# Attention and a two-of-eight expert layer: scatter buffers, load order, plan and side pieces rearranged

**Profile.** One profiled execution on the slowest core, in us unless ns is written; L12 is line 12 of the kernel. 1 busy time (PEld: TensorE's weight loads), 2 busy tenths in 40 slices (PEclk: granted clock), 3 DMA queues, 4 the chain that ended last, 5 costly groups with the idle time before them and its releaser, 6 DMA issues. The chain is left out here.

```text
span 1863.6 us, 33009 instructions; the slowest of 8 cores (1838.0 to 1863.6 us)
## 1 busy us (share of the span) xinstructions
PE 1493.5 (80%) x10402; PEld 844.6 (45%) x10402; DVE 692.2 (37%) x1928; ACT 802.4 (43%) x1096; POOL 407.0 (22%) x461
## 2 busy tenths in 40 slices
PE   3877887878888889898986057999999998788770
PEld 2333233322233212222222046899999996566550
DVE  3466566644444433333126523332333221000164
ACT  0144665676667678888970022111111112222223
POOL 1000011210110111111200333111002105777650
PEclk8889698988999978999986557999999999999995
DMA  8411011210110142001000453589997989785567
GB/s 147 68 23 23 2 36 39 58 30 18 29 30 12 40 69 52 30 18 63 13 1 29 91 135 102 99 147 150 158 157 120 157 135 236 144 150 109 129 187 248
DMA packets 88531, 162.29 MB, mean 87 GB/s; under 512 B 13177, under 2 KB 57993, under 8 KB 87984
## 3 DMA queue, kind: packets, MB, share of 16 engines
q0 software_dynamic: 38032, 108.08, 32.8%
q1 hardware_dynamic: 50336, 52.11, 9.2%
HBM read 206.35 MB, written 40.21 MB: 132 GB/s over the span
## 5 line engine op out<-in xcount | busy, mean ns | idle before, releaser
L645 ACT ACTIVATE PT<-pS 128x1024 bf16<-128x1024 f32 (+3 forms) x640 | 540.2, 904 | 230.9 <-PE pS L571 193.7
L1120 PE MATMUL pGU<-W,XT 128*128 x4524 | 552.0, 277 | 51.6 <-issue 47.7
L1120 PEld LDWEIGHTS pGU<-W,XT 128*128 128x128 bf16 x4524 | 435.0, 99 | 142.4 <-issue 88.9
L590 PE MATMUL pAV<-PT,Vs 128*128 128x512 bf16 (+3 forms) x1280 | 382.5, 379 | 81.6 <-DVEq L723 48.7
L571 PE MATMUL pS<-QZ,KT 64*128 64x512 bf16 (+3 forms) x1280 | 246.6, 379 | 31.1 <-ACT PT L645 28.6
L1200 ACT ACTIVATE sG<-pGU 128x512 bf16<-128x512 f32 x110 | 64.5, 587 | 340.8 <-PE pGU L1120 340.8
L571 PEld LDWEIGHTS pS<-QZ,KT 64*128 64x128 bf16 x1280 | 68.0, 94 | 290.5 <-issue 286.8
L590 PEld LDWEIGHTS pAV<-PT,Vs 128*128 128x128 bf16 x1280 | 85.5, 100 | 230.1 <-issue 209.7
L1235 DVE TENSOR_TENSOR hN<-sG,pGU 128x512 bf16<-128x512 bf16 x110 | 74.1, 673 | 277.6 <-ACT sG L1200 277.4
L1063 POOL DMA_INDIRECT ybuf<-ys,dest x156 | 155.1, 994 | 80.8 <-ACT ys L1215 44.0
L1215 ACT ACTIVATE ys<-pGU,wslot 128x256 bf16<-128x256 f32 x156 | 70.1, 474 | 198.8 <-PE pGU L1120 156.6
(11 more groups left out here) (182 smaller groups left out, 1261.5 us busy)
## 6 DMA issues: line engine op xcount, KB each, us to landing
W<-w_gu POOLq DMA_DIRECT2D x88, 512.0 KB, 16.4
W<-w_dn POOLq DMA_DIRECT2D x32, 512.0 KB
xtt<-xt POOLq DMA_DIRECT2D x16, 512.0 KB, 5.2
xqt<-xq SPq DMA_DIRECT2D x16, 512.0 KB, 4.3
out_q<-og SPq DMA_DIRECT2D x16, 512.0 KB, 3.3
hsp<-hT SPq DMA_DIRECT2D x63, 128.0 KB, 9.8
XT<-hsp SPq DMA_DIRECT2D x9, 896.0 KB, 30.1
xfd<-xsc SPq DMA_DIRECT2D x16, 256.0 KB, 2.1
```

Of the source, the lines that this page charges most:

```text
L590: te.matmul(pAV[i][:, q:512], Vf[:, c:c + 128], PT[n % NPT][:, i, q:512], start=(kc == 0), stop=(kc == 8 * g + 7)).then_inc(av, 1)
L645: s.activation(PT[n % NPT][:, :, q:512], pS[n % 2][:, :, q:512], AF.Exp, bias=0.0, scale=SCALE).then_inc(expd, 1)
L1120: return te.add_instruction(mybir.InstMatmult(name=nc.get_next_instruction_name(), start_tensor_calc=first, stop_tensor_calc=final, tile_s ...
```

**Old kernel.**

| what | value |
|---|---|
| time, median of 3 runs | 1866.28 us (1863.73 to 1952.07) |
| profiled execution: time, span of its slowest core | 1865.17 us, 1863.6 us |
| spans of the 8 cores | 1838.0 to 1863.6 us |
| granted TensorE clock of the cores | 0.889 to 0.899 |
| PE, PEld, DVE, ACT, POOL busy | 1493.5, 844.6, 692.2, 802.4, 407.0 us |
| DMA | 162.29 MB in 88531 packets, mean 87 GB/s |

**Task.**

```python
# x: 4 x 4096 x 1024, H = 16 heads, E = 8 experts, 1408 hidden units
def exterior(p1, p2):                       # 4-vectors -> normalised 6-vectors
    L = stack([p1[i]*p2[j] - p1[j]*p2[i] for i, j in PAIRS]); return L / norm(L)
L_q = exterior(x_bigram @ W1_q, x_bigram @ W2_q)
L_k = exterior(x @ W1_k, x @ W2_k)
a   = softmax(causal(einsum(L_q, L_k @ J6.T) * 6**-0.5))
x   = layernorm(x + (a @ (x @ W_v + b_v)) @ W_o + b_o)
w, e = top_k(softmax(x @ w_router), 2)      # weights divided by their sum
y   = sum over the two experts of w * ((silu(x @ w_gate[e]) * (x @ w_up[e])) @ w_down[e])
out = layernorm(x + y)
```

**Change tried.** Plan: its tiles move into a class used by both blocks; the count and the plan's VectorE operations run at the end of the first block, and GpSimd zeroes the row buffers there. W1's eight loads go one after every fourth gather. The down projection has 15 buffers for scattered items (four of them in XT's last slot); the smaller parts of a column's down weights come in one load each. In attention, a side piece is put on the step at which a new head pair's first product waits, `exterior` is split over two steps, and W0's loads avoid steps with other GpSimd work. In the last tiles a tile is normalised between the next one's two projection halves. The first wait for constants moves to `turn_kq`. The closing normalisation is reordered, with a third of ScalarE's columns given to VectorE.

```diff
 # side_table
+        pos = [lo + (hi - lo) * i // len(seq) for i in range(len(seq))]
+        starts = [step_no(g, p, 0) + LAG for p in range(8) if lo <= step_no(g, p, 0) + LAG < hi]
+        fixed = {}
         for i, x in enumerate(seq):
-            at_step[lo + (hi - lo) * i // len(seq)].append(x)
+            if x[0] == "kq" and starts:
+                b = min(starts, key=lambda s: abs(s - pos[i]))
+                if b not in fixed.values() and all(b > fixed[m] for m in fixed):
+                    fixed[i] = b
+        for b in starts:
+            if b not in fixed.values():
+                i = min((i for i in range(len(seq)) if i not in fixed), key=lambda m: abs(pos[m] - b))
+                if all((b > fixed[m]) == (i > m) for m in fixed):
+                    fixed[i] = b
+        for i, b in fixed.items():
+            pos = [min(s, b) if m < i else max(s, b) if m > i else b for m, s in enumerate(pos)]
+        for s, x in zip(pos, seq):
+            at_step[s].append(x)
 # after_table
-            at_step["rn"][min(n + 3, SIDE_STEP["turn", i, 0])].append(i)
-            at_step["lk"][min(n + 3, SIDE_STEP["turn", i, 0])].append(i)
+            at_step["ex"][n + 1].append(i)
+            at_step["rn"][min(n + 4, SIDE_STEP["turn", i, 0])].append(i)
+            at_step["lk"][min(n + 4, SIDE_STEP["turn", i, 0])].append(i)
+W0_AT = quiet_steps(W0_STEP, NE, 4)
 # phase_ab, GpSimd, after the steps
+            g.wait_ge(av, 2 * NSTEP)
+            for b in plan.xg:
+                g.memset(b[:], 0.0)
             for t in range(LATE, NSLOT):
                 send_rows(t)
 # phase_ab, TensorE
             def turn_kq(j, b):
+                te.wait_ge(consts, 32)
...
-            te.wait_ge(consts, 32)
             for x in FIRST:
...
             for x in FINAL:
                 side_work(x)
+            te.wait_ge(ranked, NSLOT)
+            te.matmul(pS[0][:, 0, 0:8], cst[:, 128:256], maccb[:], start=True, stop=True).then_inc(count, 1)
 # phase_ab, VectorE
                     v.tensor_tensor(outer[:, s], one, two, ALU.mult)
                 v.drain()
+
+            def exterior_rest(j):
                 Lb = L[j % 2]
...
+                for j in AFTER["ex"][n]:
+                    exterior_rest(j)
...
-                if kind == "xh":
+                if kind == "wo" and k and t > LATE:
+                    norm_rows(t - 1)
+                    split_late(t - 1)
+                if kind == "xh" and t == NSLOT - 1:
                     norm_rows(t)
                     split_late(t)
                 take_side(x)
+            v.wait_ge(count, 1)
+            v.tensor_copy(plan.n_t[:], pS[0][:, 0, 0:8])
...
 # phase_d
-    NY = 8
-    ys = [at("ys%d" % i, [128, 256], BF16, A_SG + 512 * i) for i in range(NY)]
+    NY = 15
+    ys = [at("ys%d" % i, [128, 256], BF16, A_SG + 512 * i if i < 8 else A_HT + 512 * (i - 7)) for i in range(11)]
+    ys += [XT[:, 8 + i // 2, 7, 256 * (i % 2):256 * (i % 2) + 256] for i in range(NY - 11)]
 # phase_d, GpSimd
             def load_down(q, e):
-                if q % 2 == 0:
-                    g.dma_start(out=WB[1][:, e, :], in_=wd_h[q][:, e, 0:2048]).then_inc(wd_in[0], 16)
+                g.dma_start(out=WB[1 - q % 2][:, e, :], in_=wd_h[q][:, e, 0:2048]).then_inc(wd_in[q % 2], 16)
+                if e == 0 and q % 2 == 0:
                     if q:
-                        g.dma_start(out=WE[:, e, :], in_=wd_h[q][:, e, 2048:2816]).then_inc(wd_in[0], 16)
-                else:
-                    g.dma_start(out=WB[0][:, e, :], in_=wd_h[q][:, e, 0:2048]).then_inc(wd_in[1], 16)
-                    g.dma_start(out=WF[:, e, :], in_=wd_h[q][:, e, 2048:2304]).then_inc(wd_in[1], 16)
-                    g.dma_start(out=XT[:, e, 7, :], in_=wd_h[q][:, e, 2304:2816]).then_inc(wd_in[1], 16)
+                        g.dma_start(out=WE[:], in_=wd_h[q][:, :, 2048:2816]).then_inc(wd_in[0], 16)
+                elif e == 0:
+                    g.dma_start(out=WF[:], in_=wd_h[q][:, :, 2048:2304]).then_inc(wd_in[1], 16)
+                    g.dma_start(out=XT[:, 0:NE, 7, :], in_=wd_h[q][:, :, 2304:2816]).then_inc(wd_in[1], 16)
...
-            load_gu(1)
-            g.wait_ge(planned, 1)
-            g.wait_ge(zeroed, 1)
             for i in range(NI):
...
+                if i % 4 == 3 and i // 4 < NE:
+                    g.dma_start(out=WB[1][:, i // 4, :], in_=wgu_h[1][:, i // 4, :]).then_inc(w_in[1], 16)
 # phase_d, ScalarE, closing normalisation
-                    s.activation(og[:, t, 0:768], R[:, t, :], AF.Identity, bias=lnv[:, t:t + 1],
+                    if t == 4 * b + 2 and b < 3:
+                        inverse_stds(b + 1)
+                    s.activation(og[:, t, 0:512], R[:, t, 0:512], AF.Identity, bias=lnv[:, t:t + 1],
                                  scale=rst[:, t:t + 1]).then_inc(out_s, 1)
 # phase_d, VectorE, closing normalisation
+                if b < 3:
+                    last_stats(b + 1)
                 for t in range(4 * b, 4 * b + 4):
+                    v.tensor_scalar(og[:, t, 512:768], R[:, t, 512:768], rst[:, t:t + 1], lnv[:, t:t + 1], ALU.mult, ALU.add)
                     v.tensor_scalar(og[:, t, 768:1024], tr[:, t, :], rst[:, t:t + 1], lnv[:, t:t + 1], ALU.mult, ALU.add)
```

More of the change, by code:

```diff
@@ L55, in quad_items, with __init__ @@
     return min(4, NI - 4 * j)
+class Plan:
+    def __init__(self, at):
+        o = A_HR
+        self.n_t = at("n_t", [128, NE], F32, o)
+        self.cmpk = at("cmpk", [128, NE, 16], F32, o + 64)
+        self.blk_t = at("blk_t", [128, NE], F32, o + 640)
+        self.cumt = at("cumt", [128, NE, NE], F32, o + 704)
+        self.cum = at("cum", [128, NE], F32, o + 960)
+        self.le = at("le", [128, NI, NE], F32, o + 1024)
+        self.lc = at("lc", [128, NI, NE], F32, o + 2304)
+        self.ei = at("ei", [128, NI], F32, o + 3584)
+        self.ce = at("ce", [128, NI], F32, o + 3744)
+        self.rk = at("rk", [128, NI], F32, o + 3904)
+        self.ni = at("ni", [128, NI], F32, o + 4064)
+        self.inv = at("inv", [128, NI], F32, o + 4224)
+        self.xrow = at("xrow", [128, NI], F32, o + 4384)
+        self.idx = at("idx", [128, NI], U32, o + 4544)
+        self.e7 = at("e7", [128, NI], F32, o + 4704)
+        self.adr = at("adr", [128, NI, 12], F32, o + 4864)
+        self.metas = at("metas", [128, NI, 4], F32, o + 6752)
+        self.hi = at("hi", [128, NI], F32, o + 7392)
+        self.t39 = at("t39", [128, NI], F32, o + 7552)
+        self.xg = [at("xg%d" % i, [128, XROW], BF16, A_W1 + 49152 + 2080 * i) for i in range(4)]
+        self.tab = at("tab", [128, NI, 12], I32, A_TAB)
 def build_program():
@@ L93, in build_program @@
         w0_in = (at("W0", [128, NE, 2048], BF16, A_W0), sem("w0"))
+        plan = Plan(at)
         with ExitStack() as st:
             phase_ab(nc, st, sem, at, xt_h, xq_h, kvalid_h, ident_h, tri_h, qsign_h, wkq_h, wv_h, bv_h, wo_h, bob_h, wr_h,
-                     ctab_h, xdisp_h, xfd_h, wgu_h, ident, ctab, cst, maccb, epsb, w0_in)
+                     ctab_h, xdisp_h, xfd_h, wgu_h, ident, ctab, cst, maccb, epsb, w0_in, plan)
         with ExitStack() as st:
             phase_d(nc, st, sem, at, wgu_h, wd_h, out_h, xdisp_h, xfd_h, hsp_h, ybuf_h,
-                    ident, ctab, cst, maccb, epsb, w0_in)
+                    ident, ctab, cst, maccb, epsb, w0_in, plan)
     return nc
@@ L126 @@
 LATE = 12
+QUIET = 8
 W0_STEP = step_base(NG - 1) + 8
@@ L190, in after_table @@
                "hl": [[] for _ in range(NSTEP)], "xb": [[] for _ in range(NSTEP)],
-               "re": [[] for _ in range(NSTEP)], "rp": [[] for _ in range(NSTEP)], "xq": [[] for _ in range(NSTEP)],
+               "re": [[] for _ in range(NSTEP)], "rp": [[] for _ in range(NSTEP)], "xq": [[] for _ in range(NSTEP)], "ex": [[] for _ in range(NSTEP)],
                "send": [[] for _ in range(NSTEP)]}
@@ L218, with quiet_steps @@
 AFTER = after_table()
+def quiet_steps(first, count, gap):
+    steps = []
+    n = first
+    while len(steps) < count:
+        if n >= NSTEP - 8 or not any(AFTER[k][m] for k in ("xb", "hl") for m in range(n, min(n + QUIET, NSTEP))):
+            steps.append(min(n, NSTEP - 1))
+            n += gap
+        else:
+            n += 1
+    return steps
+W0_AT = quiet_steps(W0_STEP, NE, 4)
 PAIR_END = {last_step(i) + LAG + 1: i for i in range(31)}
 def phase_ab(nc, st, sem, at, xt_h, xq_h, kvalid_h, ident_h, tri_h, qsign_h, wkq_h, wv_h, bv_h, wo_h, bob_h, wr_h,
-             ctab_h, xdisp_h, xfd_h, wgu_h, ident, ctab, cst, maccb, epsb, w0_in):
+             ctab_h, xdisp_h, xfd_h, wgu_h, ident, ctab, cst, maccb, epsb, w0_in, plan):
     sb = lambda *a: st.enter_context(nc.sbuf_tensor(*a))
@@ L299, in phase_ab @@
     ready = sem("ready")
+    count = sem("count")
     ones = sem("ones")
@@ L404, in _ @@
                     nxt += 1
[L405 to L410, removed]
                 for t in AFTER["xb"][n]:
@@ L416, in _ @@
                     send_rows(t)
```

(113 more changed lines are left out.)

1 line of the change is left out of this document (removed).

**Outcome.** Faster: a run takes 3.3% less time than it did.

The changed kernel takes 1805.94 us (median of 4 runs, 1803.05 to 1808.49) against 1866.28 us for the kernel before (median of 3 runs, 1863.73 to 1869.86). The ratio of the mean times is 0.9674 with a 95% interval of 0.9643 to 0.9705: faster by 3.3%. Its profiled execution took 1803.62 us, with a span of 1802.1 us on the slowest core, spans of 1782.2 to 1802.1 us, and granted TensorE clocks of 0.912 to 0.919. In some executions, with and without the change, one half of the chip takes longer; the comparisons leave these out (of the kernel before one of 1952.07 us, with which its median would be 1868.07 us), so that one time each is left of the kernels with the whole exterior product and with eight buffers.

What follows compares the result with a forecast made beforehand. Attention's TensorE waits, the passage to the experts and the down projection's scatters were taken to set the end; 26 - 2 + 4 + 18 + 10 = 56 us, from 1866 to 1810 us, range 1787 to 1838.

Steps and rivals of the forecast that it cites:

- the term for attention: Attention: side pieces in TensorE's 48.7 us accumulator and 28.5 us mask waits, plus the split exterior product, save 18 us.
- down projection: Down projection: fifteen buffers and fewer load issues shorten ScalarE's waits for scatters, worth about 10 us.
- closing normalisation: Closing normalisation: about even, since VectorE takes on what ScalarE gives up.
- Passage: From attention to the experts: early plan and loads after the gathers bring the first gather sooner, 26 us less; surest term.
- 2 us given back among the gathers: Gathers to the experts: spread weight loads fall into GpSimd's waits for a free row buffer and cost only 2 us.
- hidden waits for scatters: Down projection: ScalarE's waits of up to 5.0 us put down to TensorE are mostly waits for scatters.
- Late tiles: Last tiles: normalising a late tile between its projection halves cuts part of a 4.34 us wait, three times: about 4 us.

**Why the prediction was right, and which terms were wrong.**

The measured time, 1805.94 us, lies 4 us below the forecast of 1810 us. That is partly luck: the term for attention was 20 us too small, and those for the down projection and the closing normalisation were 16 and 5 us too favourable.

The main cause of the 60 us (from 1866.28 to 1805.94 us) is two things, each undone alone. Putting side pieces at the start of each head pair takes 25 to 31 us out of attention: with the pieces at even distances again that stage took 891.4 us, with the change 860.8 us (861 to 867 us in four kernels with this attention), and the kernel 1838.02 us. Issuing the second chunk's weights behind the gathers, with the plan made early, takes 25 us out of the passage to the experts, less about 3 us in the gathers that follow: with the loads ahead again the kernel took 1829.84 us.

*Passage: right.* Forecast 26 us less, 2 us given back among the gathers; measured 23.3 and 1.3 us. The 2 us that the forecast gave a gather from issue to landing were 3.6 us up to TensorE's first use of the rows. The rows had been held up by the queue. With only the loads put back and the plan left early, TensorE got its first row 24.5 us after the gather's issue, against 3.6 us, and the early plan by itself saved nothing; loads behind the gathers with a late plan were not tried, so how the gain would split without the early plan is open. The Trainium skill, page "DMA: Bandwidth & Descriptors", section "Two DMAs through the same engine are not ordered", says that descriptors of one queue on one DMA engine start in order; the 24.5 us behind 4 MB of weights agree.

*Attention: right mechanism, size off by half.* Forecast 18 us, measured 37.9. The forecast was that side pieces work in TensorE's waits at a pair's start, and they do: its waits for the copies of the accumulators fell from 48.7 to 17.9 us on the same core. But the term counted waits alone and left out what a wait does to the clock. Of the 35 us that moving the pieces saved on core 3, 26 were busy time: the same 4100 matmuls took 749.4 instead of 775.6 us, at a mean clock of 0.93 instead of 0.90. In the trace with even places, three waits of 1.6 us together at a pair's start are followed by eight matmuls that take 3.19 us instead of 1.89 us, at a granted clock of 0.57 where it had been 1.00 ahead of the waits. The Trainium skill, page "TensorE: Matmul & The Clock Gate", section "HAM oscillation — how this bites in real kernels", tells of matmuls that run at the lower clock after a wait for data; the trace agrees on that, though the wait told of there is one long one and here there are three of 0.43 to 0.67 us. A higher clock alone is not the gain: with repeated score matmuls put into these waits the clock rose just as far, and the stage took 900.2 us, since the filler cost about 29 us, where the clock gave back 27. Splitting the exterior product, which the forecast counted in, brought nothing beside the new places: undone alone, the stage stayed at 860.7 us. What makes the other 7 us of the stage was not tried; they are hardly more than the 6 us by which it differs between kernels with the same attention.

*Down projection: wrong in sign.* Forecast 10 us less, measured 5.9 us more (3.5 to 5.9 us in four kernels with this down projection). The step that failed is the reading of ScalarE's long waits for TensorE as hidden waits for scatters, and so as the pace. With fifteen buffers the open waits for scatters went from 12.3 us (median over the cores) to none, and the waits for TensorE grew from 157.8 to 175.0 us: ScalarE reached the next item earlier and waited there for TensorE. Late scatters had cost no time per item that shows: columns two to four took 62.6, 64.6 and 63.6 us before and 63.9, 63.9 and 64.5 us after. Fewer load issues were booked as a gain, and with the small parts of the down weights in eight loads again the stage took 255.3 us; so the large loads at the column's start likely cost 2 to 5 us, most of it in the first column (65.6 to 67.9 us with them, 62.8 and 63.3 us without). By what way they cost it is not shown. With eight buffers again, beside the large loads, the stage took 264.9 us, so the fifteen likely win back 5 us or a little more of what these loads cost; with small loads they win nothing that shows (254.0 us with eight, 255.3 us with fifteen).

*Closing normalisation: wrong, 4.6 us more where it was to be even.* ScalarE and VectorE used to alternate, in a period of 6.28 us for four tiles. Before (core 3, timeline):

```profile
1836.88 0.69 DVE L1336 TENSOR_TENSOR tl<-tl,th 128x1024 bf16<-128x1024 bf16 x1 [0.19 <-issue]
...
1841.59 1.38 DVE L1350 TENSOR_SCALAR og<-tr,rst,lnv 128x256 f32<-128x256 bf16 x4
1843.10 3.79 ACT L1225 ACTIVATE og<-R,lnv,rst 128x768 f32<-128x768 bf16 x4 [1.87 <-DVEq L1351]
1843.16 0.69 DVE L1336 TENSOR_TENSOR tl<-tl,th 128x1024 bf16<-128x1024 bf16 x1 [0.19 <-issue]
```

After (core 6), VectorE makes half of the columns, is idle for at most 0.2 us at a time in the stretch shown, and its period is 7.63 us:

```profile
1777.23 0.69 DVE L1388 TENSOR_TENSOR tl<-tl,th 128x1024 bf16<-128x1024 bf16 x1 [0.19 <-issue]
...
1781.01 0.41 DVE L1408 TENSOR_SCALAR og<-R,rst,lnv 128x256 f32<-128x256 bf16 x1
...
1781.33 0.41 DVE L1409 TENSOR_SCALAR og<-tr,rst,lnv 128x256 f32<-128x256 bf16 x1
...
1784.86 0.69 DVE L1388 TENSOR_TENSOR tl<-tl,th 128x1024 bf16<-128x1024 bf16 x1 [0.19 <-issue]
```

Eight small operations, in pairs 0.86 us apart, make 3.4 us where four made 1.4; the turn with ScalarE that fell away gave less than that back. This was read from the traces; undoing it was not tried.

*Late tiles and start: small misses.* Normalising a late tile earlier was to save 4 us and saved 0.8. On core 3 the wait before the first half's transposition was 4.3 us in each of the three tiles and is 1.6 to 3.0 us, but the second half, which waited 0.4 to 0.7 us, now waits 1.5 to 1.9 us for VectorE, which does the same work in another order; the last tile still waits 7.60 us. The start, not in the sum, became 3.1 us shorter, probably by the later wait for constants; this was not undone alone.

**What to carry to other kernels.**

Price a short, repeated TensorE wait twice where the granted clock falls behind it: the idle time, and what the matmuls behind it lose in clock. Fill it with work that is due anyway. Before a small transfer that everybody waits for, look at what was issued into the same queue just ahead of it. A long wait in a table is the pace only if the engine that it holds up does not catch up: compare time per item over the whole stage, and compare a stage between several kernels that share its code before a difference of a few us is given a cause.

**What the runs showed of the hardware.**

Not expected was how far the clock spreads a wait's cost: with side pieces put into TensorE's waits, 8.9 us less idle time in attention came with 26 us less busy time for the same matmuls (749.4 for 775.6 us, core 3). Matmuls that brought the result no further kept the clock just as high (0.93), at about 29 us of their own. And a gather issued behind 4 MB of weight loads gave TensorE its first row after 24.5 us, one issued ahead of them after 3.6 us.
